# Projecting Q together with K and V, one task ahead, and storing it in DRAM

## The diff under test

Q is projected and rotated in the first stage, as four more tasks of every strip, from the wq weights in the upper third of the arena, and stored in a new DRAM tensor `qro_d`. The projection of task i+1 is emitted ahead of the rotation and the norm matmuls of task i. The maximum of the Q norms of each strip is kept in `knmax[4 + st]`. The second stage loads only wo, fetches each tile's Q from `qro_d` into one of two buffers in the lower third of the arena, and starts with the bias. The request for the next rotation tables stands behind the V part in program order.

```diff
+            wqe2 = ar[:, 16384:20480]
+            wqo2 = ar[:, 20480:24576]
             load_w3(SATW, wqe_b, wkeT, guard=(PE, PE.n))
             load_w3(SATW, wqo_b, wkoT)
-            wk_mark = load_w3(SATW, wv_b, wvT)
+            load_w3(SATW, wv_b, wvT)
+            load_w3(SATW, wqe2, wqeT)
+            wk_mark = load_w3(SATW, wqo2, wqoT)
...
-                    for jc in range(4):
-                        kbk = jc % 2
+                    tasks = [(side, jc) for side in range(2) for jc in range(4)]
+                    pe_proj = {}
+
+                    def emit_proj(i):
+                        side, jc = tasks[i]
+                        web = wqe_b if side == 0 else wqe2
+                        wob2 = wqo_b if side == 0 else wqo2
+                        kbk = i % 2
...
-                        PE.inc(ins)
-                        W.wait(V, PE)
+                        pe_proj[i] = PE.inc(ins)
+
+                    emit_proj(0)
+                    for i, (side, jc) in enumerate(tasks):
+                        if i + 1 < len(tasks):
+                            emit_proj(i + 1)
+                        dest = kro_d if side == 0 else qro_d
+                        nacc = knacc if side == 0 else qnacc
+                        kbk = i % 2
+                        W.wait(V, PE, pe_proj[i])
...
+                    W.wait(V, DV)
+                    DV.inc(V.reduce_max(kn1[:, :], qnacc[:, :], axis=AX.X))
...
+                    DV.inc(V.reduce_max(knmax[:, 4 + st:5 + st], p_knt, axis=AX.X))
+                    dv_kn[0] = DV.n
+                    DV.inc(V.memset(qnacc[:, :], 0.0))
...
-            load_w3(SATW, wqe_b, wqeT, guard=(PE, PE.n))
-            load_w3(SATW, wqo_b, wqoT)
-            wq_mark = load_w3(SATW, wo_t, woT)
+            wq_mark = load_w3(SATW, wo_t, woT, guard=(PE, PE.n))
+            qbuf = [ar[:, 0:4096], ar[:, 4096:8192]]
...
+                def fetch_q(qt, bi):
+                    W.wait(Sy, *q_guard[bi])
+                    for s4 in SKST:
+                        W.wait(Sy, s4)
+                    qdma[qt] = (sdma(SA[bi], Sy,
+                                     qbuf[bi][:, :].rearrange("p (c f) -> p c f", f=512),
+                                     qro_d[:, :, qt * 512:(qt + 1) * 512].rearrange("c p f -> p c f")),
                                 bi)
...
-                    DV.inc(V.tensor_tensor(csc[:, 1:2], csc[:, 0:1], knmax[:, 0:1], ALU.add))
+                    W.wait(V, AC)
+                    DV.inc(V.tensor_tensor(csc[:, 1:2], knmax[:, 4 + qt:5 + qt],
+                                           knmax[:, 0:1], ALU.add))
```

More of the change, by code:

```diff
@@ L90, in build_nc @@
     kro_d = nc.dram_tensor("kro_d", [NDC, 128, S], BF16, kind="Internal").ap()
+    qro_d = nc.dram_tensor("qro_d", [NDC, 128, S], BF16, kind="Internal").ap()
     v_d = nc.dram_tensor("v_d", [H, NTC, 128, 65], BF16, kind="Internal").ap()
@@ L142, in build_nc @@
         gwT_sb = stk.enter_context(nc.sbuf_tensor("gwT_sb", [128, NDC * NE], BF16))
-        knmax = stk.enter_context(nc.sbuf_tensor("knmax", [1, 4], F32))
+        knmax = stk.enter_context(nc.sbuf_tensor("knmax", [1, 8], F32))
         arena = stk.enter_context(nc.sbuf_tensor("arena", [128, 24576], BF16))
@@ L563, in attention @@
                 knacc = ph.enter_context(nc.sbuf_tensor("knacc", [128, 512], F32))
+                qnacc = ph.enter_context(nc.sbuf_tensor("qnaccA", [128, 512], F32))
                 kn1 = ph.enter_context(nc.sbuf_tensor("kn1", [128, 1], F32))
@@ L624, in attention @@
                             T.matmul(p_ke[kbk][:, :],
-                                     wqe_b[:, dc * 512 + jc * 128: dc * 512 + (jc + 1) * 128],
+                                     web[:, dc * 512 + jc * 128: dc * 512 + (jc + 1) * 128],
                                      abuf[ab][:, dc * 512:(dc + 1) * 512],
@@ L629, in attention @@
                             ins = T.matmul(p_ko[kbk][:, :],
-                                           wqo_b[:, dc * 512 + jc * 128: dc * 512 + (jc + 1) * 128],
+                                           wob2[:, dc * 512 + jc * 128: dc * 512 + (jc + 1) * 128],
                                            abuf[ab][:, dc * 512:(dc + 1) * 512],
                                            start=(dc == 0), stop=(dc == NDC - 1))
-                        PE.inc(ins)
-                        W.wait(V, PE)
+                        pe_proj[i] = PE.inc(ins)
[7 more added lines that the diff above has]
+                        W.wait(V, PE, pe_proj[i])
                         W.wait(V, STB, tmark[0])
-                        W.wait(V, SKST[2 * (jc % 2)], kst_guard[2 * (jc % 2)])
-                        W.wait(V, SKST[2 * (jc % 2) + 1], kst_guard[2 * (jc % 2) + 1])
+                        W.wait(V, SKST[2 * kbk], kst_guard[2 * kbk])
+                        W.wait(V, SKST[2 * kbk + 1], kst_guard[2 * kbk + 1])
                         co = cosb[:, jc * 512:(jc + 1) * 512]
                         si = sinb[:, jc * 512:(jc + 1) * 512]
-                        klo = kst[2 * (jc % 2)]
-                        khi = kst[2 * (jc % 2) + 1]
+                        klo = kst[2 * kbk]
+                        khi = kst[2 * kbk + 1]
                         V.tensor_tensor(t1[:, :], p_ke[kbk][:, :], co, ALU.mult)
@@ L653, in attention @@
                         W.wait(Sy, DV, dv_rope_st)
[L654 to L659, removed]
+                        kst_guard[2 * kbk] = sdma(
+                            SKST[2 * kbk], Sy,
+                            dest[jc, :, st * 512:(st + 1) * 512], klo[:, :])
+                        kst_guard[2 * kbk + 1] = sdma(
+                            SKST[2 * kbk + 1], Sy,
+                            dest[4 + jc, :, st * 512:(st + 1) * 512], khi[:, :])
                         for ki, kt in ((0, klo), (1, khi)):
@@ L668, in attention @@
                             W.wait(V, PE)
-                            DV.inc(V.tensor_tensor(knacc[:, :], p_kn[ki][:, :], knacc[:, :],
-                                                   ALU.max))
+                            DV.inc(V.tensor_tensor(nacc[:, :], p_kn[ki][:, :],
+                                                   nacc[:, :], ALU.max))
                             dv_kn[ki] = DV.n
-                    if st + 1 < 4:
-                        fetch_tables(st + 1, dv_rope_st)
+                    W.wait(V, DV)
+                    DV.inc(V.reduce_max(kn1[:, :], qnacc[:, :], axis=AX.X))
+                    W.wait(T, DV)
+                    W.wait(T, DV, dv_kn[0])
+                    PE.inc(T.transpose(p_knt, kn1[:, :], idf_sb[:, :]))
+                    W.wait(V, PE)
+                    DV.inc(V.reduce_max(knmax[:, 4 + st:5 + st], p_knt, axis=AX.X))
+                    dv_kn[0] = DV.n
+                    DV.inc(V.memset(qnacc[:, :], 0.0))
                     for sub in range(4):
@@ L698, in attention @@
                             vs[:, :].rearrange("p (h f) -> p h f", f=65))
+                    if st + 1 < 4:
+                        fetch_tables(st + 1, dv_rope_st)
                     a_guard[ab] = (PE, PE.n)
@@ L702, in attention @@
                 W.wait(T, DV)
-                PE.inc(T.transpose(p_knt[:, :], kn1[:, :], idf_sb[:, :]))
+                W.wait(T, DV, dv_kn[0])
+                PE.inc(T.transpose(p_knt, kn1[:, :], idf_sb[:, :]))
                 W.wait(V, PE)
-                DV.inc(V.reduce_max(knmax[:, 0:1], p_knt[:, :], axis=AX.X))
-            load_w3(SATW, wqe_b, wqeT, guard=(PE, PE.n))
-            load_w3(SATW, wqo_b, wqoT)
-            wq_mark = load_w3(SATW, wo_t, woT)
+                DV.inc(V.reduce_max(knmax[:, 0:1], p_knt, axis=AX.X))
+            wq_mark = load_w3(SATW, wo_t, woT, guard=(PE, PE.n))
+            qbuf = [ar[:, 0:4096], ar[:, 4096:8192]]
             with ExitStack() as ph:
                 phase_barrier()
[L713 to L722, removed]
                 csc = ph.enter_context(nc.sbuf_tensor("csc", [1, 4], F32))
                 bias_sb = ph.enter_context(nc.sbuf_tensor("bias_sb", [128, 1], F32))
-                kbuf = kbuf_v
                 vbuf = [ph.enter_context(nc.sbuf_tensor(f"vbq{i}", [128, 2 * 16 * 65], BF16))
                         for i in range(2)]
+                kbuf = kbuf_v
                 Ebuf = Ebuf_v
@@ L733, in attention @@
                 O_sb = ph.enter_context(nc.sbuf_tensor("O_sb", [128, NDC * 512], BF16))
-                p_qe = ph.enter_context(nc.psum_tensor("pqe", [128, 512], F32))
-                p_qo = ph.enter_context(nc.psum_tensor("pqo", [128, 512], F32))
                 p_sc = [ph.enter_context(nc.psum_tensor(f"psc{i}", [128, 512], F32))
-                        for i in range(2)]
+                        for i in range(4)]
                 p_pv = [ph.enter_context(nc.psum_tensor(f"ppv{i}", [65, 512], F32))
@@ L745, in attention @@
                 dv_zb_used = {}
-                def c_of(h):
-                    return h // 2 if h < 8 else 4 + (h - 8) // 2
```

(62 more changed lines are left out.)

## The program it belongs to

```python
Q = _apply_rope(jnp.einsum('bsd,ed->bse', x, wq), cos, sin)
K = _apply_rope(jnp.einsum('bsd,ed->bse', x, wk), cos, sin)
V = jnp.einsum('bsd,ed->bse', x, wv)
...
scores = jnp.einsum('bhqd,bhkd->bhqk', Q, K) / math.sqrt(DIM_K)
weights = jax.nn.softmax(scores, axis=-1)
out = jnp.einsum('bhqk,bhkd->bhqd', weights, V)
...
return jnp.einsum('bsd,ed->bse', out, wo_w) + wo_b
```

## Where the time went without the edit

| what | value |
|---|---|
| median of 3 executions | 5336.27 us (5334.1 to 5622.64) |
| profiled execution, device time | 5334.72 us |
| its span on the slowest core | 5333.7 us |
| TensorE matmul busy | 3967.5 us (74%) |
| VectorE busy | 2445.7 us (46%) |
| ScalarE busy | 1031.9 us (19%) |
| attention block, in the trace | about 1800 to 3560 us |
| hbf<-h_d, 1024 KB, issue to landing | 5.5 us (median) |
| arena<-kro_d, 512 KB, issue to landing | 3.5 us (median) |

### Its profile

How to read it: one execution, slowest core, us unless ns; L and a number is a source line. 1 busy time by engine, 2 the same in 40 slices (tenths; PEclk the granted TensorE clock), 3 DMA queues, 4 the chain that set the end, 5 groups by cost and what they waited for, 6 DMA issues and landing times.

```text
span 5333.7 us, 50864 instructions; the slowest of 8 cores (5302.9 to 5333.7 us)
## 1 busy us (share of the span) xinstructions
PE 3967.5 (74%) x16282; PEld 1598.0 (30%) x16561; DVE 2445.7 (46%) x4103; ACT 1031.9 (19%) x1782; POOL 828.9 (16%) x638
## 2 busy tenths in 40 slices
PE   1269999999999534537666676652399999999997
PEld 0123444444444211111111111111133444444443
DVE  3443655565556523322322323334354556555654
ACT  0010111111111000017365372640011111101110
POOL 1221322232223000000000000002121222222221
PEclk9999999999999766767877787775599999999999
DMA  2033123313330158542121220200331330333032
GB/s 75 20 73 64 42 54 72 72 38 58 71 72 18 32 81 49 37 85 33 32 38 18 48 39 10 40 8 20 67 71 24 67 76 25 71 64 79 24 72 71
DMA packets 387937, 268.15 MB, mean 50 GB/s; under 512 B 221589, under 2 KB 344662, under 8 KB 387680
## 3 DMA queue, kind: packets, MB, share of 16 engines
q0 software_dynamic: 82608, 117.53, 14.5%
q1 hardware_dynamic: 305072, 147.35, 13.6%
HBM read 352.95 MB, written 29.43 MB: 72 GB/s over the span
## 4 chain that ended last, share of the span: by engine, by line
PE 68%; DVE 15%; issue 5%; DMA 5%; ACT 3%; POOL 2%; SPq 1%; DVEq 0%; ACTq 0%; another core or an unknown queue 0%; POOLq 0%
PE pm2f L495 17%; PE pt1ef L435 15%; PE pt1of L442 15%; PE ppv L940 5%; DVE rz L884 4%; PE psc L920 2%; POOL htmf L289 2%; PE pqe L920 1%; DMA v_d<-vsb 1%; PE pm2f L501 1%; PE pgbf L421 1%; DVE l1f L455 1%; ACT arena L930 1%; PE pqe L809 1%; PE pke L624 1%
## 5 line engine op out<-in xcount | busy, mean ns | idle before, releaser
L435 PE MATMUL pt1ef<-hbf,arena 128*128 128x512 bf16 x4020 | 965.2, 380 | 78.8 <-DMA arena<-w1oT 74.0
L495 PE MATMUL pm2f<-arena,acgf 128*128 128x512 bf16 x4014 | 927.5, 389 | 85.2 <-POOL acgf L476 65.8
L442 PE MATMUL pt1of<-hbf,arena 128*128 128x512 bf16 x4002 | 959.6, 380 | 4.9
L476 POOL TENSOR_TENSOR acgf<-pqf,gbcf 128x512 bf16<-128x512 f32 x512 | 650.6, 1271 | 1721.7 <-DVE pqf L470 1721.7
L506 DVE TENSOR_TENSOR x_sb<-pm2f,x_sb 128x512 f32<-128x512 f32 x512 | 354.2, 692 | 698.2 <-PE pm2f L495 545.0
L495 PEld LDWEIGHTS pm2f<-arena,acgf 128*128 128x128 bf16 x4096 | 401.3, 100 | 628.0 <-issue 184.3
L460 ACT ACTIVATE slf<-v0f 128x512 f32<-128x512 f32 x512 | 322.6, 630 | 1317.2 <-DVE v0f L451 1317.1
L435 PEld LDWEIGHTS pt1ef<-hbf,arena 128*128 128x128 bf16 x4096 | 396.2, 98 | 593.5 <-issue 126.7
L442 PEld LDWEIGHTS pt1of<-hbf,arena 128*128 128x128 bf16 x4096 | 401.5, 98 | 485.2 <-issue 3.3
L455 DVE TENSOR_SCALAR l1f<-pt1of,b1o_sb 128x512 f32<-128x512 f32 x512 | 384.6, 751 | 318.3 <-PE pt1of L442 318.3
L884 DVE RECIPROCAL rz<-ppv 1x512 bf16<-1x512 f32 x64 | 214.5, 3352 | 571.1 <-PE ppv L940 570.1
(11 more groups left out here) (159 smaller groups left out, 2144.6 us busy)
## 6 DMA issues: line engine op xcount, KB each, us to landing
hbf<-h_d SPq DMA_DIRECT2D x64, 1024.0 KB, 5.5
arena<-w1eT POOLq DMA_DIRECT2D x16, 2048.0 KB, 21.7
arena<-w1oT POOLq DMA_DIRECT2D x16, 2048.0 KB, 14.7
arena<-w2T POOLq DMA_DIRECT2D x32, 1024.0 KB, 10.8
vbq<-v_d SPq DMA_DIRECT2D x32, 520.0 KB, 7.2
arena<-kro_d SPq DMA_DIRECT2D x32, 512.0 KB, 3.5
x_sb<-x SPq DMA_DIRECT2D x1, 8192.0 KB
h_d<-hsf SPq DMA_DIRECT2D x32, 256.0 KB, 2.5
```

Of the source, the lines that this page charges most:

```text
L435: ins = T.matmul(p_t1e[bk][:, :], w1e_b[:, dc * D + ic * 128: dc * D + (ic + 1) * 128], hbuf[hb][:, dc * 512:(dc + 1) * 512], start=(dc == ...
L442: ins = T.matmul(p_t1o[bk][:, :], w1o_b[:, dc * D + ic * 128: dc * D + (ic + 1) * 128], hbuf[hb][:, dc * 512:(dc + 1) * 512], start=(dc == ...
L476: PL.inc(G.tensor_tensor(acgv[:, ic, tt * 512:(tt + 1) * 512], pp[bk][:, :], gbc[:, :], ALU.mult))
L495: ins = T.matmul(pm[:, :], acgv[:, ic, tc * 128:(tc + 1) * 128], w2_b[wb][:, ic * 512:(ic + 1) * 512], start=(ic == 0), stop=(ic == NDC - ...
```

## Timing with the edit

Change in run time: -2.0%.

The changed kernel took 0.9804 of the time of the kernel before, 95% interval 0.9793 to 0.9815: about 105 us less. The medians of all ten executions of each are 5232.28 us and 5334.67 us. Some executions of every kernel show a lower granted clock on one half of the chip or on both and take longer (the trace taken with these was one, 5503.8 us), so ratios and intervals here go by the others, and the profile is of such a one, of the same kernel run again beside the first experiments (0.9804, interval 0.978 to 0.9827).

The account below looks back on a forecast made before the run. The prediction took the K and Q projections to be bound by a serial hand-over between TensorE and VectorE. Removing 256 us and adding 124 us gave 132 us less, 5204 us; it predicted 5205 us, range 5175 to 5245.

Parts of the forecast that it names:

- The mechanism, VectorE's own work sets the length of a task: K/V strips: with projection one task ahead, a task falls from about 13.4 us to VectorE's 8.4 plus a little, 8.7.
- Tasks of 9.9 us if the clock fell to 1.2 GHz at each projection: Strips: projection needs 6.8 us and a task about 9.9, 38 us worse in all, the range's upper end.
- The Q stage gone three times, 54 us each, 162: Second stage, query tiles after the first: 56 us of Q stage each, 2 of bias work stay, 162 us removed.
- Two wq loads moved ahead, 22 us: Ahead of the first strip: two weight loads of 10.2 us with their gaps add 22 us.
- The start of the second stage, 94 us less: First tile, wo load to first scores: 101 us removed, less 7 for fetching Q and the first K/V pair.
- The V part of a strip, taken to stay as it was: Strips: each grows 25.5 us, four times 102, from tasks and the Q maximum, with no term for V's stores.
- The strongest way to be slower, attention at a lower clock (5380 us): Attention tiles: clock falls from 0.79 to 0.62, TensorE work grows 44 us per tile, four times 175; chance of slower 0.03.

Follow-up runs that it names:

- the first experiments: Four runs on one chip: changed kernel again, 0.9804 of before; move without task ahead, 1.0022; task ahead without move, 0.981; changed kernel with four V buffers, 0.9822.

## Review

### Why the kernel became 2% faster, and where the prediction held and missed

The main cause: TensorE projects the next block of K or Q while VectorE rotates the present one. A task (one column block of K or Q: projection, rotation, norms) took 13.6 us with the projection behind the norm matmuls and mostly takes 7.9 to 8.3 us with it ahead. Taking that order back and leaving the move of Q in place put the kernel at 1.0022 of before (1.0001 to 1.0043). The order alone, without the move, gave 5224 us against 5325 before and 5215 for the changed kernel on the same chip, nearly the whole gain; on another chip it gave 0.9878 (0.979 to 0.9966). On the first chip moving Q to the strips pays for itself and adds some 9 us; on the other the changed kernel wasn't run.

The prediction was 5205 us, 131 us less, in a range of 5175 to 5245; measured were 5232 and 105 us less. Between the traces of the two kernels it is 107 us, some 25 short of the 132 that the terms sum to: 22 at the start of the second stage, 6 in the Q stages, 2 in the loads moved ahead and 10 in the second expert block, against 15 better in the strips. The terms:

- **The mechanism, VectorE's own work sets the length of a task: right, its size too cautious.** Forecast 8.7 us, measured mostly 7.9 to 8.3. Where TensorE runs at 2.4 GHz the norm matmul takes 0.38 us and not 0.58, which the forecast had taken from a stretch that began at 1.2 GHz; VectorE's wait for it falls from 0.84 to 0.63 us, twice in a task. The granted clock over the strips is 0.79 where it was 0.70. 32 tasks of about 8.0 us make this some 20 us better than forecast. The forecast also let TensorE start the next task only behind VectorE's last maximum, which ends at 2203.95; in the trace of the kernel before its matmuls start at 2202.95, right behind the second norm matmul:

```profile
2202.95 1.48 PE L624 MATMUL pke<-aab,arena 128*128 128x512 bf16 x3
```

  That is 13.1 us from one task to the next, the figure that the strips were summed with, and not 13.4.
- **Tasks of 9.9 us if the clock fell to 1.2 GHz at each projection, the upper end of the range: did not happen.** Where the first eight projection matmuls do take 3.4 us, the task takes 8.1 to 8.3 us, as the projection still fits beside the rotation.
- **The Q stage gone three times, 54 us each, 162: right within 6.** From the first output matmul to the end of the last tile the traces differ by 156.0 us.
- **Two wq loads moved ahead, 22 us: right**, 23.7 measured.
- **The start of the second stage, 94 us less: mis-sized, and the largest miss of the sum.** Measured 71.9. The wo load took 29.4 us in place of 18.5 for the wqe load that it replaced, and the fetches of Q, K and V behind it some 15 us, not 7. The chain of the kernel before showed a sign of it (start, duration, what):

```profile
2255.64 18.49 DMA arena<-wqeT
2274.67 10.23 DMA arena<-wqoT
2285.43 16.99 DMA arena<-woT
```

  Of two loads of 1 MB the first behind the strips took 18.5 us and the second 10.2, and wo is 2 MB. With V stored in long runs the wo load took 15.2 us and the whole start 30.8 us against 48.0: 14 of these 17 us are in the wo load, which had V stores under way beside it, and 3 in the fetches, whose layout of V was changed too.
- **The V part of a strip, taken to stay as it was: the step that failed.** The prediction had four times 25.5 us for the strips and no term for V's stores, and lengthened the strips by tasks alone. The waits for V stores went from 70.5 to 90.3 us on the slowest core (with those for K's stores behind them, from 59 to 91 us on the average core), and were 50.4 us where the tasks were slow again. The strips still grew by 86.8 us only, not 102, and by 68.7 us where no V store was waited for. Each store is 2048 pieces of 130 bytes and lands in 12.8 us before and 20.2 us after (medians), on the same queue as K's and Q's stores. Four staging buffers in place of two took this wait away and put 47 and 43 us at two other places that had 5 and 30, with no gain (0.9822, interval 0.9734 to 0.9909). With the same bytes in 2080-byte pieces a store lands in 2.1 us, the kernel before gains 1.5%, and the change is worth 146 us, on another chip than the one where it was worth 105.
- **The strongest way to be slower, attention at a lower clock (5380 us): did not happen.** The window of 225 us in the first tile has the same 0.79 granted clock and 159.9 us of matmuls.

So the forecast was near for partly the wrong reasons, which is luck: strips some 33 us too dear (102 against the 68.7 without waits for V stores) stood against a loss to the V stores and at the start of the second stage that it did not have. The kernel with the task ahead in the K strips alone shows that loss most plainly: 11 us gained (0.998, interval 0.9964 to 0.9995) with short runs, 67 us with long ones. The two were measured on two chips, and the first has slow V stores: the same K strips took 309.5 us there and 274.6 us on a third chip, against 323.2 us in the kernel before, so the 11 us are not what the change gives everywhere.

With long runs the order alone in both stages wasn't run. Twice the 67 us that twelve tasks gave would be 134 us for twenty-four, an estimate, against the 146 us of the changed kernel, so there too the order would be most of it.

That the short pieces are what makes the stores slow agrees with the Trainium skill, "DMA: Bandwidth & Descriptors", section "Specifications", which has at least 512 bytes for a transfer at line rate and below that a read-modify-write in the DMA engine. The trace bears out the slowness, 12.8 to 24.1 us against 2.1. A read-modify-write it doesn't show: the bytes read from HBM are 352.95 MB with either layout of the kernel before.

Two things stay open. Of the 40 us by which the change gains more with long runs (measured on different chips), the traces place 18 in the strips (68.7 us longer in place of 86.8) and 7 at the start of the second stage (79.0 shorter in place of 71.9). The other 15 are in the first loads and in the second expert block, which no edit touched and which was 10.2 us longer in the changed kernel's trace and 0.6 us shorter in the trace with long runs. And why a V store of the same size lands later when tasks are faster wasn't isolated: less time between strips, and all eight cores storing at once, could both do it. The chip matters as well: with one and the same kernel (the order alone, V in short runs) the median landing was 16.3 to 19.5 us by core on one chip and 19.3 to 25.0 us on another.

### What to carry to other kernels

An engine that stands waiting for half of each step because of the order in its own queue is the first thing to fix: issue the next step's work ahead of this step's small dependent matmul, and the step becomes as long as the longer engine. Before sizing such a gain, look at what shares the loop with the step: the packets of the stores' DMA queue took 51% of the engines' time in the strips before, 65% in the changed kernel and 91% in the one with K alone ahead, and a queue that is half full of short pieces is the next limit. Here more buffers for the late stores gained nothing clear, and longer contiguous pieces 1.5% of the kernel before. Before sizing the load behind a stage, ask what is still under way when it starts.

### What the runs showed of the hardware

A store of 260 KB in 130-byte pieces took 12.8 us in the kernel before, 20.2 us in the changed kernel and 24.1 us with K alone ahead (medians on the slowest core), and 2.1 us in 2080-byte pieces. While the short pieces were stored with K alone ahead, 17 to 24 GB/s moved in most slices of the strips with the engines over 90% busy. Two chips differed in it: the same kernel's stores landed in 16.3 to 19.5 us by core on one and in 19.3 to 25.0 us on the other, and its time was 5224 us and 5279 to 5301 us.

The output projection began at 1.2 GHz for longer in some tiles than in others: in the first tile of the changed kernel three groups of eight matmuls took 3.5 us each (granted clock 0.50 from 2645 to 2659 us, with TensorE busy all that time) before one took 1.83, and in the second tile only the first did. Over the four tiles that was about 11 us more TensorE time than before, where each tile had one slow group; TensorE had stood idle for VectorE's reciprocals just ahead of it in both. No run isolated what sets it.
